# Two-level top-k in the routers of a six-stage block, x loaded in one go, scan constants made later

**Profiler page.** How to read it: one execution, slowest core, us unless ns; L and a number is a source line. 1 busy time by engine, 2 the same in 40 slices (tenths; PEclk the granted TensorE clock), 3 DMA queues, 4 the chain that set the end, 5 groups by cost and what they waited for, 6 DMA issues and landing times. The chain is left out here.

```text
span 2663.0 us, 50589 instructions
## 1 busy us (share of the span) xinstructions
PE 2119.7 (80%) x14924; PEld 1484.3 (56%) x14924; DVE 1616.1 (61%) x2431; ACT 1189.0 (45%) x1396; POOL 1154.3 (43%) x712
## 2 busy tenths in 40 slices
PE   4079994999949999999996329996779943999968
PEld 1069993777824444444544129995555522666646
DVE  4933333676647667766674863333764577666667
ACT  2012222666649777776781102221224423666622
POOL 2025442777838667666672014442001121444400
PEclk9579996999979999999998759998889975999989
DMA  4949953666665434444430819983211100000001
GB/s 148 345 147 300 300 145 110 189 193 197 190 153 101 80 72 90 90 79 79 76 67 26 311 61 293 301 261 74 79 37 48 56 24 24 28 28 32 24 28 48
DMA packets 513027, 328.36 MB, mean 123 GB/s; under 512 B 278817, under 2 KB 479905, under 8 KB 500257
## 3 DMA queue, kind: packets, MB, share of 16 engines
q1 hardware_dynamic: 494496, 301.95, 38.8%
q0 software_dynamic: 18432, 25.18, 5.0%
HBM read 230.60 MB, written 100.66 MB: 124 GB/s over the span
## 5 line engine op out<-in xcount | busy, mean ns | idle before, releaser
L1176 POOL TENSOR_TENSOR attn_total<-attn_total,attn_pr 128x1024 f32<-128x1024 f32 x128 | 309.5, 2418 | 146.1 <-ACT attn_pr L1198 137.5
L1193 ACT ACTIVATE attn_pr<-attn_pS 128x1024 f32<-128x1024 f32 x256 | 247.6, 1019 | 173.1 <-PE attn_pS L1220 172.4
L1234 PE MATMUL attn_pO<-attn_pr,attn_vs 128*64 128x512 f32 x1024 | 248.0, 604 | 18.2 <-DVE attn_raw L1103 10.4
L1198 ACT ACTIVATE attn_pr<-attn_pr 128x2048 f32<-128x2048 f32 x128 | 244.9, 1913 | 9.8
L869 POOL TENSOR_TENSOR heads_rn<-heads_ss,const_minus_half 128x16 f32<-128x16 f32 x64 | 208.1, 3264 | 77.2 <-DVE heads_ss L825 76.4
L631 PE MATMUL moe_b_pH<-moe_b_xgT,moe_b_w 128*128 128x128 f32 x1536 | 186.2, 281 | 0.0
L631 PE MATMUL moe_a_pH<-moe_a_xgT,moe_a_w 128*128 128x128 f32 x1536 | 185.0, 280 | 0.0
L631 PEld LDWEIGHTS moe_b_pH<-moe_b_xgT,moe_b_w 128*128 128x128 f32 x1536 | 177.4, 194 | 7.9 <-issue 7.9
L631 PEld LDWEIGHTS moe_a_pH<-moe_a_xgT,moe_a_w 128*128 128x128 f32 x1536 | 176.2, 193 | 7.9 <-issue 7.9
L1172 POOL TENSOR_TENSOR attn_total<-attn_pr 128x1024 f32<-128x1024 f32 x64 | 152.0, 2376 | 60.6 <-ACT attn_pr L1198 60.0
L938 PE MATMUL heads_pc<-heads_w,heads_xT 128*128 128x512 f32 x384 | 153.3, 399 | 8.7 <-DVE heads_xT_lo L818 8.7
(11 more groups left out here) (415 smaller groups left out, 4796.2 us busy)
## 6 DMA issues: line engine op xcount, KB each, us to landing
moe_a_w<-in_w SPq DMA_DIRECT2D x48, 1024.0 KB, 6.1
qkv<-heads_qkv SPq DMA_DIRECT2D x96, 512.0 KB, 3.3
moe_b_w<-in_w SPq DMA_DIRECT2D x48, 1024.0 KB, 6.1
attn_qk<-qkv SPq DMA_DIRECT2D x256, 128.0 KB, 3.1
attn_vs<-qkv SPq DMA_DIRECT2D x64, 256.0 KB, 2.9
moe_a_w<-in_w SPq DMA_DIRECT2D x48, 256.0 KB, 8.8
moe_b_w<-in_w SPq DMA_DIRECT2D x48, 256.0 KB, 8.4
all_x<-x SPq DMA_DIRECT2D x16, 512.0 KB, 6.3
```

What stands on the lines that cost most here:

```text
L1176: pool.tensor_tensor(total[:, p], total[:, p], pr[:, b, :, j, :], ALU.add).then_inc(added, 1)
L1193: act.activation(pr[:, p % 2, :, j, :], pS[:, j % 2], ACT.Tanh).then_inc(tanh_ready, 1)
L1198: act.activation(keys, keys, ACT.Exp, scale=CLAMP * DH ** -0.5).then_inc(exp_ready, 1)
L1234: last = pe.matmul(pO[rows, :], vs[:, p % 4, j, rows], pr[:, p % 2, v, j, :], start=(j == 0), stop=(j == GT - 1))
```

**Timings so far.**

| | us |
|---|---|
| time, median of 3 (lowest to highest) | 2664.59 (2662.28 to 2668.45) |
| the profiled execution's own time | 2664.69 |
| its span | 2663.0 |
| VectorE busy in the span | 1616.1 (61%) |
| PE busy in the span | 2119.7 (80%) |

**Computes.**

```python
def _L0_ffn_ref(x, Wr, W1, b1, W2, b2):
    cap = int(CAP_FACTOR * T / E)              # 1.5 * 4096 / 48 = 128
    logits = xf @ Wr.T
    vals, idx = jax.lax.top_k(logits.T, cap)   # each expert: its 128 largest of 4096 tokens
    w = jax.nn.softmax(vals, axis=-1)
    xg = xf[idx]
    ...
    out = jnp.zeros_like(xf).at[idx.reshape(-1)].add(y.reshape(-1, D))
```

**Modification.**

`max` and `match_replace` run per block of 512 tokens (five rounds, 40 leaders), the first block's while later groups are still normalised, and then over the 160 leaders of a row; `max_index` still runs over the 2048 logits, which stay unchanged. The flag also goes up where equal values straddle two groups of eight, or where a block's 40th leader is not below the 88th value; then all 16 rounds run over 2048. VectorE's normalising and SyncE's stores are unrolled and wait on constants, the store waits go from SyncE to VectorE, and in the first router all eight loads of x are issued at once. Constants used by the scan alone are made by POOL at the end of the scan stage's projection, one unused constant is gone. The core of the diff:

```diff
@@ Constants, in the first block: these lines go to scan_constants (never is dropped)
-                pool.affine_select(out=self.tri[:], ...)
-                pool.affine_select(out=self.shift[:], ...)
-                pool.affine_select(out=self.ident_b[:], ...)
-                pool.memset(self.never[:], 0.0).then_inc(made, 1)
-                pool.memset(self.wrap[:], 0.0).then_inc(made, 1)
-                pool.memset(self.pick[:], 0.0).then_inc(made, 1)
-                pool.wait_ge(made, 5)
-                for part in range(3):
-                    pool.affine_select(out=self.pick[:], in_=self.pick[:], pattern=[[-1, 16], [0, P]],
-                                       compare_op=ALU.not_equal, fill=1.0, base=-16 * part, channel_multiplier=1
-                                       ).then_inc(made, 1)
-                    pool.wait_ge(made, 6 + part)
-                pool.affine_select(out=self.never[:], ...)
-                pool.affine_select(out=self.wrap[:], ...)
                 pool.drain().then_inc(self.ready, 1)
+    def scan_constants(self, pool):
+        ...
@@ moe_stage
+BLOCK_ROUNDS = 5
+BLOCKS = HALF // SEQ
-PICKED = 3 * FIRST + 6
+PICKED = BLOCKS * (2 * BLOCK_ROUNDS - 1) + 3 * FIRST - 1 + 10
...
@@ block.sync
+                    def store_xn(i, u):
+                        wait_at(sp, norm.xn_ready, 2 * i + (u + 1), ready)
+                        if i:
+                            sp.wait_ge(xn_store[u], 16 * i)
+                        sp.dma_start(xn_out[i + u * (GROUPS // 2)], norm.xn[:, u]).then_inc(xn_store[u], 16)
+
+                    if load:
+                        for i in range(GROUPS // 2):
+                            for u in range(2):
+                                group = i + u * (GROUPS // 2)
+                                sp.dma_start(x_all[:, group], x_dram[group * SEQ:(group + 1) * SEQ, :]
+                                             .rearrange("(t p) d -> p t d", p=P)).then_inc(each_landed[group], 16)
+                            if i == 0:
+                                sp.wait_ge(wr_zero, 1)
+                                sp.dma_start(wr[:, :, 0:EXPERTS], wr_dram).then_inc(wr_landed, 16)
...
+                    for i in range(GROUPS // 2):
                         for u in range(2):
+                            store_xn(i, u)
...
@@ block.vector
+                    def moments(i, u):
+                        group = i + u * (GROUPS // 2)
+                        if load:
+                            dve.wait_ge(each_landed[group], 16)
+                        norm.moments_of(dve, ready, i, u, group, False)
+
+                    def normalise(i, u):
+                        if i:
+                            dve.wait_ge(xn_store[u], 16 * i)
+                        norm.normalise(dve, ready, i, u, i + u * (GROUPS // 2))
+
+                    def lead(i):
+
+                        dve.wait_ge(logits_kept, 2 * i + 4)
+                        block = logits[:, i * SEQ:(i + 1) * SEQ]
+                        for k in range(BLOCK_ROUNDS):
+                            eight = leaders[:, i, 8 * k:8 * k + 8]
+                            link(dve.max(eight, work[:, i] if k else block))
+                            if k < BLOCK_ROUNDS - 1:
+                                link(dve.match_replace(work[:, i], eight, work[:, i] if k else block, -3.4e38))
+
+                    moments(0, 0)
+                    for i in range(GROUPS // 2):
+                        for u in range(2):
+                            if (i, u) != (last_i, 1):
+                                moments(*ahead(i, u))
+                            normalise(i, u)
+                        if i > 1:
+                            lead(i - 2)
+                    lead(BLOCKS - 2)
+                    lead(BLOCKS - 1)
...
+                    forty = leaders[:].rearrange("p b k -> p (b k)")
+                    link(dve.tensor_copy(doubt[:, 10:10 + BLOCKS], leaders[:, :, 8 * BLOCK_ROUNDS - 1]))
                     for k in range(FIRST):
                         eight = vals[:, 8 * k:8 * k + 8]
-                        link(dve.max(eight, logits[:]))
-                        link(dve.max_index(idx[:, 8 * k:8 * k + 8], eight, logits[:]))
-                        link(dve.match_replace(logits[:], eight, logits[:], -3.4e38))
+                        link(dve.max(eight, forty))
+                        if k < FIRST - 1:
+                            link(dve.match_replace(forty, eight, forty, -3.4e38))
+                    for k in range(FIRST):
+                        link(dve.max_index(idx[:, 8 * k:8 * k + 8], vals[:, 8 * k:8 * k + 8], logits[:]))
...
+                    link(dve.tensor_tensor(doubt[:, 0:FIRST - 1], vals[:, 8:8 * FIRST:8], vals[:, 7:8 * FIRST - 1:8], ALU.is_ge))
+                    link(dve.tensor_tensor(doubt[:, 10:10 + BLOCKS], doubt[:, 10:10 + BLOCKS],
+                                           vals[:, last_so_far:last_so_far + 1].to_broadcast([P, BLOCKS]), ALU.is_ge))
+                    for rows in (slice(0, EXPERTS), slice(64, 64 + EXPERTS)):
+                        link(dve.tensor_reduce(more[rows, 0:1], doubt[rows], AX.X, ALU.max))
                     dve.wait_ge(more_psum, 1)
...
                     with dve.If_ne(some, 0):
                         rest = 0
-                        for k in range(FIRST, ROUNDS):
+                        for k in range(ROUNDS):
@@ mamba_stage, projection, block.gpsimd
                     with pool.Fori(0, GROUPS // 2) as i:
                         for u in range(2):
                             roots(i, u)
+                    const.scan_constants(pool)
```

More of the change, by code:

```diff
@@ L90, in __init__ @@
         self.ident_b = s.sb("ident_b", [P, P], BF16)
-        self.never = s.sb("never", [P, P], BF16)
         self.pick = s.sb("pick", [3 * 16, 16, P], BF16)
@@ L96, in __init__ @@
         self.ready = s.sem("ready")
+        self.more_made = s.sem("more_made")
         made = s.sem("made")
@@ L116, in _ @@
                                        fill=0.0, base=base, channel_multiplier=cm)
[L117 to L122, removed]
@@ L132, in _ @@
[L132 to L136, removed]
-                pool.drain().then_inc(self.ready, 1)
+                pool.drain().then_inc(self.ready, 1)
+    def scan_constants(self, pool):
+        made = self.more_made
+        pool.affine_select(out=self.tri[:], in_=self.ones[:], pattern=[[1, P]], compare_op=ALU.is_ge,
+                           fill=0.0, base=0, channel_multiplier=-1)
+        pool.affine_select(out=self.shift[:], in_=self.ones[:], pattern=[[-1, P]], compare_op=ALU.is_equal,
+                           fill=0.0, base=-1, channel_multiplier=1)
+        pool.affine_select(out=self.ident_b[:], in_=self.ones[:], pattern=[[-1, P]], compare_op=ALU.is_equal,
+                           fill=0.0, base=0, channel_multiplier=1)
+        pool.memset(self.wrap[:], 0.0).then_inc(made, 1)
+        pool.memset(self.pick[:], 0.0).then_inc(made, 1)
+        pool.wait_ge(made, 2)
+        for part in range(3):
+            pool.affine_select(out=self.pick[:], in_=self.pick[:], pattern=[[-1, 16], [0, P]],
+                               compare_op=ALU.not_equal, fill=1.0, base=-16 * part, channel_multiplier=1
+                               ).then_inc(made, 1)
+            pool.wait_ge(made, 3 + part)
+        pool.affine_select(out=self.wrap[:], in_=self.wrap[:], pattern=[[-1, P]], compare_op=ALU.not_equal,
+                           fill=1.0, base=P - 1, channel_multiplier=1)
@@ L309, in moe_stage @@
             logits = r.sb("logits", [P, HALF])
+            work = r.sb("work", [P, BLOCKS, SEQ])
+            leaders = r.sb("leaders", [P, BLOCKS, 8 * BLOCK_ROUNDS])
+            doubt = r.sb("doubt", [P, 16])
             vals = r.sb("vals", [P, CAP])
@@ L313, in moe_stage @@
             far = r.sb("far", [P, 2])
-            open_ = r.sb("open_", [P, 2])
             more = r.sb("more", [P, EXPERTS])
@@ L330, in moe_stage @@
             wr_zero, wr_landed = r.sem("wr_zero"), r.sem("wr_landed")
-            norm.xn_stored = r.sem("xn_stored")
             xn_store = r.sems("xn_store", 2)
+            each_landed = r.sems("each_landed", GROUPS)
             acc_set = r.sem("acc_set")
@@ L349, in _ @@
                 def _(sp):
-                    def fetch_x(i):
-                        for u in range(2):
[L352 to L378, removed]
@@ L379, in _ @@
-                    store_xn(last_i - 1)
-                    store_xn(last_i)
+                    def store_xn(i, u):
[12 more added lines that the diff above has]
+                                sp.dma_start(wr[:, :, 0:EXPERTS], wr_dram).then_inc(wr_landed, 16)
+                    else:
+                        sp.wait_ge(wr_zero, 1)
+                        sp.dma_start(wr[:, :, 0:EXPERTS], wr_dram).then_inc(wr_landed, 16)
@@ L390, in _ @@
                                  zero[:].unsqueeze(1).to_broadcast([P, TOKENS // P, D])).then_inc(acc_set, 16)
```

(26 more changed lines are left out.)

**Estimate beforehand.** Each router was taken as bound by VectorE alone, the first finally by SyncE's transfers, which cut its gain from 39 to 36.5 us. With 24 in the second, 60.5 off 2664.6 gave 2604 us, range 2592 to 2617.

**Effect.** Change in run time: -2.3%.

| | before | after |
|---|---|---|
| time, median (lowest to highest), us | 2664.45 (2662.28 to 2668.45), 4 runs | 2600.95 (2600.05 to 2605.85), 4 runs |
| ratio, with its 95% interval | | 0.9771 (0.9758 to 0.9785) |
| the profiled execution's own time and span, us | 2664.69, 2663.0 | 2601.28, 2599.6 |
| VectorE busy, us | 1616.1 | 1589.6 |

The kernel became 63.5 us faster. In the views, x8 at the end of a line means that eight instructions are merged into it. First the timeline of the kernel after, for the stretch that the earlier trace rows shows of before: VectorE's first load of work, the first normalised group's statistics, lead 0, the last normalised groups, the second level, and the end of the selection; then the same two ends in the second router.

A forecast was written before the change was run, and what follows sets the result against it.

The forecast's parts named there:

- lead 0: Five maxima and four replacements over the first 512 logits, placed inside each router's normalising; forecast to cost 6.9 us.
- A pass costs its elements plus some 0.15 us: Router passes on VectorE: 1.04 ns an element plus some 0.15 us fixed, so 0.69 us for 512 elements.
- the added doubt operations: Extra VectorE work for the doubt flag in each router: 0.6 us, within the 56.3 forecast where 84.4 was.
- The waits: Normalising on VectorE: no store stalls, about 8 us back in the first router; unrolled waits, 3 in the second.
- The constants: Start of the first block: moved constants let routers start at 2.35, not 12.6, gaining 10 us; hidden in the later projection.
- The first router's transfers: SyncE's transfers, done 25.5 us before the block ended, move up only about 11 us, limiting the gain to 36.5 us.
- VectorE's part of the sum: First router: start 10, waits 8, lead 0 minus 7; the last store moves up only about 11 us.
- Nothing else moves: Whole kernel: only the two routers' gains, 36.5 + 24 = 60.5 us, were taken off 2664.6.
- The doubt flag stays down: Either router: if the flag goes up, all sixteen rounds run, 114 us, ending near 2718; slower given chance 0.04.

The follow-up runs named there:

- a variant of it that took 687.1 us there: The changed kernel with all four leads after the normalising instead of the first one within it; 2600.66 us, ratio 0.9754.

**Why the prediction was right in its time, and where it was not.**

The forecast was 2604 us, between 2592 and 2617; the kernel took 2600.95 instead of 2664.45. The main cause of the gain is the shorter passes of VectorE's top-k: with the two-level top-k alone in the old kernel, the stretch that holds a router shrank by 23.0 us in the first expert stage and 23.2 in the second, 46.2 of the 68.9 us that the whole change gave there. The earlier start and the normalising without its old waits gave the rest: with only the top-k undone, 19.4 and 3.9 us were left. The halves add up to 42.4 and 27.1 us; measured together they give 42.1 and 26.8. In whole times they don't add up (2643.61 us with the top-k alone, 2653.28 with all but the top-k), mainly because attention, which neither touches, took 24.1 and 6.4 us longer in their profiles.

Step by step:

- *A pass costs its elements plus some 0.15 us.* It held. A pass over 512 took 0.695 and 0.675 us (0.69 forecast), and the maxima of 160, 512 and 2048 elements (0.328, 0.695 and 2.295 us) give 1.04 ns an element and 0.16 us fixed. From the last normalised group to the end of the passes it took 55.08 us, where 56.3 with the added doubt operations was forecast; those, and a longer gap behind the flag, took 0.92 more.
- *Lead 0, the five rounds over the first 512 logits, costs 6.9 us inside the normalising, hidden in nothing.* It held: with all leads moved behind the normalising the first gather stood at 111.04 us against 110.99, and the kernel took 2600.66 us. That leaders are found "during normalising" is not what gains: VectorE does both, one after the other.
- *The waits give back 8 us in the first router and 3 in the second.* Slightly too small. Without lead 0, the first normalising shrank from 37.81 to 34.77 - 6.8 = 28.0 us, the second from 30.6 to 33.1 - 6.8 = 26.3. What the moved waits, the unrolled loops and the early loads of x gave of this was not measured one by one.
- *The constants give 10 us and hide in the later projection.* It held: made at the start again, they put the first gather 9.0 us later, while the stretch with the projection took 274.0 us without them and 274.1 with them.
- *The first router's transfers end last and limit its gain to 36.5 us.* This is the step that failed, by the size of one term. It let the transfers move up by only 11 us, as VectorE's part of the sum would (10 + 8 - 7). They ended 16.8 us earlier, at 109.7 instead of 126.4. VectorE's last group was normalised 14.2 us earlier (41.75 instead of 55.93): 11.1 from the start and the first load of x, 9.8 from the waits, less 6.8 for lead 0. And SyncE's own waits were left out: in the old kernel it waited for each store of the normalised x to land before it issued the next transfer, 2.6 us behind the last one; in the changed kernel it doesn't, so the first transfer behind the stores was issued 18.3 us earlier (42.19 instead of 60.53). Of these the transfers took 1.6 back by running longer. With 16.8 in place of 11 the limit is 25.5 + 16.8 = 42.3 us, and the gain was 42.1. The transfers stood level with the selection, 0.2 us ahead of the block's end, and ending them 6.5 us earlier moved the first gather not at all.
- *Nothing else moves.* This was not said but summed, and it was wrong: attention took 684.8 us instead of 672.7, and 680.2 in a second profile of the same kernel. That the total came within about 3 us of the forecast is in part luck: the routers gave 68.9 us where 60.5 was forecast, and the rest of the kernel took 5.5 of it back.
- *The doubt flag stays down.* It did: 1.6 us pass between the flag's copy at 99.00 and the next operation at 100.64 us in the first router, 1.1 in the second, and each router runs its 31 maxima (20 in the leads, 11 behind them) and no more.

For attention the traces show the mechanism, and a part stays open. In five of its eight sequences a cast on VectorE and an addition on POOL become ready within about 0.1 us of each other. When POOL starts first, the cast takes 2.6 us instead of 0.43, PE waits 3.80 us instead of 1.48, and behind that wait its granted clock falls for a few microseconds (0.62 to 0.82 in windows of 6 us there, so for a part of each at the lower of its two levels, 1.2 GHz; 1.00 in the kernel before). Attention's loss divided by the number of such places is 2.5 to 3.2 us: 0 of 16 casts in the old kernel, 4 in the changed one, 5 in a variant of it that took 687.1 us there. It is not the start time: the old kernel started some 10 us later had none and took 673.6 us. What shifts the two engines by a tenth of a microsecond was not found. In the changed kernel VectorE was idle for 0.25 to 0.27 us ahead of these casts instead of 0.14, for no cause that the profile shows; with the one-level top-k put back it was idle for 0.14 and POOL came 0.1 us sooner. The two-level top-k alone in the old kernel is another case: attention took 696.8 us without a long cast. There VectorE stood idle for some 3 us in each of five sequences, and the trace has loads of instructions inside attention's loop that the old and the changed kernel don't have. That VectorE waited for its code is likely, but not shown.

**What to carry to other kernels.**

A chain of passes over one long row is priced by its elements: find the values on short pieces and keep the long passes for what needs them, and expect no more than the elements saved, since work put "inside" a stage of the same engine is paid there as well. Before a queue of transfers is taken as the limit, list what that queue itself waited for, and see which of these waits the change takes away: here 4 us of them were missed. And cut both profiles at common instructions before crediting a change with its net time; here an untouched stage took back 12.1 of the 68.9 us that the routers gave.

**What the runs showed of the hardware.**

- A cast of 128x512 on VectorE takes 0.43 us alone and 2.62 us when a POOL addition of 128x1024 (2.4 us) has started 0.03 us before it; started 0.13 us ahead of POOL it is not held. The order of the two starts tells all 128 casts of eight profiles apart: the 18 that started 7 ns or more behind an addition took 2.6 us, the others 0.43. The Trainium skill ("SBUF — State Buffer", section "Who interferes with whom") says that a cast on VectorE can enter a mode that takes a pair of SBUF ports shared with GpSimd, and that "Whoever issues first gets the shared pair for the whole instruction". The traces here agree, 2.62 us against 0.43, by that rule; no run of this case took POOL's work away.
- With two VectorE operations in a row and POOL adding back to back, each of the two can be held by one POOL addition: 2.62 and then 2.65 us, where the second takes 0.75 at its shortest.
- The top-k operations `max` and `match_replace` cost the same per element at every length tried, 1.04 ns: `max` took 328, 695 and 2295 ns over 160, 512 and 2048 elements, `match_replace` 309, 675 and 2276. `max_index`, tried over 2048 alone, took 2285, and 92 ns pass to load the eight values ahead of each of the latter two.
